# Four gather passes of a graph kernel: merged TensorE signals, 24 row slots and a lag of four in the first pass

**Profile.** The page is one execution under the profiler, slowest core; times in us unless marked ns, Lnnn a source line. Parts: engine busy times, 40 slices in busy tenths (PEclk is TensorE's granted clock), DMA queues, the critical chain, the costliest instruction groups (busy, mean ns, idle before and its releaser), DMA issues. The chain is left out here.

```text
span 4836.1 us, 63807 instructions
## 1 busy us (share of the span) xinstructions
PE 3229.8 (67%) x16322; PEld 2127.0 (44%) x16322; DVE 2726.1 (56%) x7959; ACT 1887.8 (39%) x5899; POOL 2043.5 (42%) x2072
## 2 busy tenths in 40 slices
PE   1111037888888679994788877848888889655553
PEld 1111013444456457762454544636556655333332
DVE  9980015777763322224878785438777765433335
ACT  0000013545545412222666664126666656322222
POOL 1777724666630000004555550035555510366663
PEclk9999998999998789996888888979998989766665
DMA  4320015666640223346666661056666633333333
GB/s 135 106 77 3 3 45 170 201 203 200 202 114 0 51 83 116 119 139 202 177 177 178 176 174 53 33 162 186 181 171 170 180 86 131 123 91 92 92 93 76
DMA packets 294419, 601.10 MB, mean 124 GB/s; under 512 B 62357, under 2 KB 163369, under 8 KB 293225
## 3 DMA queue, kind: packets, MB, share of 16 engines
q0 software_dynamic: 132464, 386.82, 28.5%
q1 hardware_dynamic: 161657, 210.77, 13.2%
HBM read 486.99 MB, written 110.44 MB: 124 GB/s over the span
## 5 line engine op out<-in xcount | busy, mean ns | idle before, releaser
L1315 POOL DMA_INDIRECT a_rows<-table,met x568 | 543.5, 957 | 1247.4 <-POOLq L626 795.9
L2184 POOL DMA_INDIRECT rows_in<-table,met x416 | 414.7, 997 | 455.2 <-SPq L2238 266.6
L831 POOL DMA_INDIRECT rows_in<-table,met x416 | 404.9, 973 | 354.9 <-PE ps L915 120.5
L2207 PE MATMUL ps<-rows_in,hot_w 128*128 128x256 f32 x832 | 339.3, 550 | 278.4 <-ACT hot_w L2196 128.0
L587 POOL DMA_INDIRECT records<-rec,rows x391 | 417.0, 1067 | 213.6 <-issue 118.6
L2235 DVE TENSOR_TENSOR acc<-acc,ps 128x256 f32 x416 | 174.8, 420 | 370.4 <-remote 184.6
L2207 PEld LDWEIGHTS ps<-rows_in,hot_w 128*128 128x128 f32 x832 | 197.3, 263 | 420.4 <-issue 213.0
L1785 PE MATMUL ps<-a_rows,a_hot 128*128 128x260 f32 x1136 | 340.8, 429 | 46.5 <-DVE acc L1791 40.8
L1791 DVE TENSOR_TENSOR acc<-acc,ps 128x520 f32 x416 | 287.4, 691 | 128.6 <-PE ps L1785 108.3
L2196 ACT ACTIVATE hot_w<-hot,met 128x128 f32<-128x128 f32 x416 | 160.0, 399 | 453.3 <-remote 199.0
L1315 POOL DMA_INDIRECT xs<-table,met x264 | 253.1, 959 | 196.8 <-PE ps L1785 69.1
(11 more groups left out here) (385 smaller groups left out, 7102.8 us busy)
## 6 DMA issues: line engine op xcount, KB each, us to landing
table<-stage SPq DMA_DIRECT2D x75, 1024.0 KB, 4.5
a_dst_row<-slot_rows SPq DMA_DIRECT2D x104, 256.0 KB
dst_row<-slot_rows SPq DMA_DIRECT2D x52, 256.0 KB
rows_in<-table,met POOLq DMA_INDIRECT x832
by_dst<-lo_rows SPq DMA_DIRECT2D x24, 512.0 KB
by_dst<-dst_rows SPq DMA_DIRECT2D x24, 512.0 KB
a_rows<-table,met POOLq DMA_INDIRECT x568
table<-stage SPq DMA_DIRECT2D x25, 260.0 KB, 2.0
```

The lines of the kernel that those rows point to most:

```text
L831: e.indirect_dma_start(self.rows[:, n % self.RING, 0:2 * D], None, self.table, bass.IndirectOffsetOnAxis(ap=self.b.met[:, n, R_SRC:R_SRC + ...
L1315: e.indirect_dma_start(self.row(n, 0, self.width), None, self.table, bass.IndirectOffsetOnAxis(ap=b.met[:, n, self.word:self.word + 1], ax ...
L2184: e.indirect_dma_start(self.rows[:, n % self.RING, :], None, self.table, bass.IndirectOffsetOnAxis(ap=self.b.met[:, n, R_REL:R_REL + 1], a ...
L2207: e.matmul(b.ps[:, n % self.BANKS, 0:D], self.hot_w[:, n % GRP_H, :], self.rows[:, n % self.RING, :], start=True, stop=True).then_inc(self ...
```

**Starting point.**

| | before |
|---|---|
| median of 3 runs | 4819.23 us (4816.66 to 4827.83) |
| profiled execution | 4837.86 us, its span 4836.1 us |
| busy PE, DVE, ACT, POOL | 67%, 56%, 39%, 42% |
| mean granted TensorE clock | 0.863 |
| gather pass of layer 0 | sums start between 784.8 and 1410.8 us |
| gather pass of layer 1 | in the stretch 2190 to 2945 us |
| gather pass of layer 2 | in the stretch 3205 to 3935 us |
| gather pass of layer 3 | sums start between 4186.3 and 4787.5 us |

**Computes.**

```python
# layer 0: messages weighted by an edge network
edge_delta = jnp.tanh(_gelu(att_in @ att_W1 + att_b1) @ att_W2 + att_b2)
edge_weight = 1.0 + edge_scale * edge_delta
messages = messages * edge_weight
agg = jax.ops.segment_sum(messages, dst, num_segments=n_nodes)
...
# layers 1 and 2: attention with a softmax over the edges of a destination (4 and 8 heads)
m = jax.ops.segment_max(score, col_idx, num_segments=n)
ex = jnp.exp(score - m[col_idx])
denom = jax.ops.segment_sum(ex, col_idx, num_segments=n)
alpha = ex / denom[col_idx]
agg = jax.ops.segment_sum(alpha[..., None] * msg_edge, col_idx, num_segments=n)
...
# layer 3: one matrix per relation, edges weighted by a number
msg = h[edge_src] * edge_norm[:, None]
agg = jax.ops.segment_sum(msg, seg, num_segments=R * N)
```

**Change tried.** In the first three passes the semaphores `fetched`, `turned` or `hot_out`, and `summed` become one, `turns`, raised once per step by TensorE's last matmul of that step. The sums move: in layer 0 they now stand before the fetch of the step, in layers 1 and 2 behind the transposes and the fetch. In layer 0 the ring has 24 slots in place of 16, and the sums run four steps behind. In layer 3 `summed` is raised per four chunks, and the ring of weighted one-hots has eight places in place of four.

```diff
 class Messages:
-    RING = LANES * HALVES
+    RING = 24
+    LAG = 4
...
+    def fetched(self, p):
+        return p + 1
+
+    def turned(self, g):
+        return 2 * g + 3
+
+    def summed(self, n):
+        return n // 2 + self.LAG + 2
...
-            last.then_inc(self.fetched, 1)
-
-        fetch(0)
-        for t in range(self.PAIRS + 3):
-            if t + 1 < self.PAIRS:
-                fetch(t + 1)
+            return last
+
+        fetch(0).then_inc(self.turns, 1)
+        for t in range(self.PAIRS + self.LAG):
...
-                last.then_inc(self.turned, 1)
-            if t < 3:
-                continue
-            for n in (2 * (t - 3), 2 * (t - 3) + 1):
+            for n in (2 * (t - self.LAG), 2 * (t - self.LAG) + 1) if t >= self.LAG else ():
...
-                e.matmul(b.ps[:, 4 + n % 4, 0:D + ET], self.hot_w[:, n % self.AHEAD, :],
-                         self.rows[:, n % self.RING, D:2 * D + ET], start=True, stop=True).then_inc(self.summed, 1)
+                last = e.matmul(b.ps[:, 4 + n % 4, 0:D + ET], self.hot_w[:, n % self.AHEAD, :],
+                                self.rows[:, n % self.RING, D:2 * D + ET], start=True, stop=True)
+            if t + 1 < self.PAIRS:
+                last = fetch(t + 1)
+            last.then_inc(self.turns, 1)
...
-            e.wait_ge(self.summed, n + 1)
+            e.wait_ge(self.turns, self.summed(n))
...
-                e.wait_ge(self.fetched, t + 1)
+                e.wait_ge(self.turns, self.fetched(t))
...
-            if t >= 4:
-                add(2 * (t - 4))
-                add(2 * (t - 4) + 1)
+            if t > self.LAG:
+                add(2 * (t - self.LAG - 1))
+                add(2 * (t - self.LAG - 1) + 1)
...
 class Attend:
+    FIRST_ROUND = tuple(range(7)) + (13, 15)
+
+    def turn(self, k):
+
+        return self.t0 + (sum(f <= k for f in self.FIRST_ROUND) if k < WIN else len(self.FIRST_ROUND) + k - WIN + 1)
+
+    def summed(self, n):
+        return self.turn(n + WIN + 1)
+
+    def fetched(self, w, j):
+        return self.turn(max(0, w * WIN + j - 1))
+
+    def hot_out(self, g):
+        return self.turn(g * GRP_H + WIN - GRP_H + 1)
...
-                n = WIN * (w - 1) + i
+                n, last = WIN * (w - 1) + i, None
+                if n % GRP_H == 1 and 0 <= n // GRP_H + 1 < NCH // GRP_H:
+                    last = turn_hot(n // GRP_H + 1)
+                if w < NW and i < 7:
+                    last = fetch_pair(w, i + 1)
+                if i == 15 and w + 1 < NW:
+                    last = fetch_pair(w + 1, 0)
                 if n >= 1:
-                    total(n - 1)
-                if n % GRP_H == 1 and 0 <= n // GRP_H + 1 < NCH // GRP_H:
-                    turn_hot(n // GRP_H + 1)
-                if w < NW and i < 7:
-                    fetch_pair(w, i + 1)
-                if i == 15 and w + 1 < NW:
-                    fetch_pair(w + 1, 0)
+                    last = total(n - 1)
+                if last:
+                    last.then_inc(self.turns, 1)
...
 class Relations:
-        self.hot, self.hot_w = sb("hot3", [P, 2, GRP_H, P]), sb("hot_w3", [P, GRP_H, P])
+        self.hot, self.hot_w = sb("hot3", [P, 2, GRP_H, P]), sb("hot_w3", [P, 2, GRP_H, P])
...
-                e.wait_ge(self.summed, self.c0 + n - self.RING + GRP_H)
+                e.wait_ge(self.summed, (n - self.RING) // GRP_H + 1)
...
-            if n >= GRP_H:
-                e.wait_ge(self.summed, self.c0 + n - GRP_H + 1)
+                if n >= 2 * GRP_H:
+                    e.wait_ge(self.summed, n // GRP_H - 1)
...
+            if n % GRP_H == GRP_H - 1:
+                last.then_inc(self.summed, 1)
...
-            e.wait_ge(self.summed, self.c0 + m + 1)
+            e.wait_ge(self.summed, m // GRP_H + 1)
```

More of the change, by code:

```diff
@@ L46 @@
 R_SRC, R_REL, R_DST, R_TYPE, R_W, R_KEY = range(6)
+RING = 36
 GRP_T = 8
@@ L151, in __init__ @@
         self.ticks, self.node_steps = self.sem("ticks"), None
-        self.arrived = [[self.sem(f"rows{h}{j}") for j in range(LANES)] for h in range(HALVES)]
-        self.past = 0
+        self.arrived = [self.sem(f"slot{k}") for k in range(RING)]
+        self.past = [0] * RING
         self.stored, self.stores = [self.sem(f"stored{j}") for j in range(TL)], 16
         self.s_met = self.sem("records_on_chip")
-        self.weighted, self.summed, self.added = (self.sem(f"sum_{n}") for n in ("weighted", "summed", "added"))
+        self.weighted, self.added = (self.sem(f"sum_{n}") for n in ("weighted", "added"))
         self.met = sb("met", [P, NCH, REC], I32)
@@ L812, in __init__ @@
         self.b, self.acc, self.table, self.parts, self.w, self.slot_rows = b, acc, table, parts, w, slot_rows
-        self.arrived = [s for half in b.arrived for s in half]
-        self.before = b.past
-        b.past += -(-NCH // self.RING)
+        self.arrived, self.before = b.arrived, b.past
+        b.past = [n + len(range(k, NCH, self.RING)) for k, n in enumerate(b.past)]
+        b.past[self.RING:] = self.before[self.RING:]
         self.rows = sb("rows_in", [P, self.RING, 2 * D + ET])
@@ L821, in __init__ @@
         self.row_in = [sem("row_in0"), sem("row_in1")]
-        self.hot_t_made, self.fetched, self.joined, self.active = sem("hot_t_made"), sem("fetched"), sem("joined"), sem("active")
-        self.dotted, self.scaled, self.turned, self.kinds = sem("dotted"), sem("scaled"), sem("turned"), sem("kinds")
-        self.weighted, self.summed, self.added = b.weighted, b.summed, b.added
+        self.hot_t_made, self.joined, self.active = sem("hot_t_made"), sem("joined"), sem("active")
+        self.dotted, self.scaled, self.kinds = sem("dotted"), sem("scaled"), sem("kinds")
+        self.turns, self.weighted, self.added = sem("turns"), b.weighted, b.added
+    def fetched(self, p):
[4 more added lines that the diff above has]
+        return n // 2 + self.LAG + 2
     def gpsimd(self, e):
@@ L829, in gpsimd @@
             if n >= self.RING and n % 2 == 0:
-                e.wait_ge(self.summed, n - self.RING + 2)
+                e.wait_ge(self.turns, self.summed(n - self.RING + 1))
             e.indirect_dma_start(self.rows[:, n % self.RING, 0:2 * D], None, self.table,
@@ L860, in scalar @@
                 e.wait_ge(self.scaled, 2 * g + 2)
-                e.wait_ge(self.turned, g + 1)
+                e.wait_ge(self.turns, self.turned(g))
             for n in (2 * (t - 2), 2 * (t - 2) + 1):
                 if n >= self.AHEAD:
-                    e.wait_ge(self.summed, n - self.AHEAD + 1)
+                    e.wait_ge(self.turns, self.summed(n - self.AHEAD))
                 e.mul(self.hot_w[:, n % self.AHEAD, :], self.turned_hot(g)[:, n % GRP_H, :],
@@ L926, in turned_hots @@
             if g >= 2:
-                e.wait_ge(self.fetched, (g - 1) * GRP_T // 2)
-                e.wait_ge(self.turned, (g - 1) * GRP_T // GRP_H)
+                e.wait_ge(self.turns, self.fetched((g - 1) * GRP_T // 2 - 1))
+                e.wait_ge(self.turns, self.turned((g - 1) * GRP_T // GRP_H - 1))
             e.tensor_scalar(self.hot_t[:, g % 2, :, :], self.dst_row[:, g % 2, :, :], b.part_f[:, :], None, ALU.is_equal
@@ L947, in vector @@
         e.memset(self.acc[:, :, :], 0.0)
-        for t in range(self.PAIRS + 4):
+        for t in range(self.PAIRS + self.LAG + 1):
             if t % 4 == 1 and t // 4 + 1 < NCH // GRP_T:
@@ L952, in vector @@
                 for n in (2 * t, 2 * t + 1):
-                    e.wait_ge(self.arrived[n % self.RING], 16 * (self.before + n // self.RING + 1))
-                e.wait_ge(self.fetched, t + 1)
+                    e.wait_ge(self.arrived[n % self.RING], 16 * (self.before[n % self.RING] + n // self.RING + 1))
+                e.wait_ge(self.turns, self.fetched(t))
                 if t >= 3:
@@ L1127, in layer0 @@
         return rows
-RING = 36
 WIN = 16
@@ L1145, in __init__ @@
         self.ends = b.dram("chunk_ends", [3, NCH])
[L1146 to L1150, removed]
+        self.arrived, self.before = b.arrived, b.past
+        b.past = [n + 2 * len(range(k, NCH, RING)) for k, n in enumerate(b.past)]
         self.passes, self.sems = 0, {}
@@ L1240, in __init__ @@
         self.c0, self.w0, self.g0 = seg.passes * NCH, seg.passes * NW, seg.passes * NCH // GRP_T
+        self.t0 = seg.passes * (len(self.FIRST_ROUND) + NW * WIN + 1)
         seg.passes += 1
@@ L1262, in __init__ @@
         self.row_in, self.mask_in = [sem("row_in0"), sem("row_in1")], [sem("mask_in0"), sem("mask_in1")]
-        self.hot_t_made, self.fetched, self.hot_out = sem("hot_t_made"), sem("fetched"), sem("hot_out")
+        self.hot_t_made, self.turns = sem("hot_t_made"), sem("turns")
         self.scored, self.product = b.sem(f"{name}_scored"), b.sem(f"{name}_product")
@@ L1268, in __init__ @@
         self.hot_made, self.weighed, self.weighed_v = sem("hot_made"), sem("weighed"), sem("weighed_v")
-        self.summed, self.added, self.rescaled = sem("summed"), sem("added"), sem("rescaled")
```

(68 more changed lines are left out.)

**Outcome.** Change in run time: +2.4%.

| | before | after |
|---|---|---|
| median of 10 runs | 4827.83 us | 4951.39 us |
| ratio, with its 95% interval | | 1.0245 (1.0215 to 1.0274) |
| profiled execution, span | 4837.86, 4836.1 us | 4951.73, 4949.9 us |
| layer 0, first gather to last addition | 653.4 us | 659.1 us |
| layer 1, first gather to last addition | 761.9 us | 812.6 us |

The kernel is slower by 2.45%. Of the 114 us between the two spans, 50.7 + 55.6 us lie in the two attention passes, and nothing was won in the first and the last pass.

A forecast was written before the change was run, and what follows sets the result against it. A loop of TensorE, VectorE and ScalarE was taken to set the first pass, and a ring of four to bind the last. Gains 50 + 45 + 10 = 105 us, 4819 - 105 = 4714 us, range 4620 to 4815 us.

The forecast's parts named there:

- an addition waits for a fetch pair that it did not need: Attention passes: merged signals and sums after the fetch delay additions; between 25 us gained and 25 us lost expected in each.
- 5 us won in each pass: Two attention passes: the net gain taken in each, 10 us together, within 25 us gained to 25 us lost.
- the strongest way to a slower time: Attention passes: fetches exposed between addition and next sum, 250 us lost against 95 won, about 4975 us; slower 0.13.
- 50 us expected: First pass: lag of four and 24 slots take back 50 of GpSimd's 120.5 us idle for slots.
- GpSimd's gather rate: First pass: 1.20 us per gather, 501 us for 416 in a 630 us pass, bounding the gain at 120 us.
- 45 us expected: Last pass: eight buffers and one signal per four chunks win 45 us of at most 77 us.
- The ring of four one-hots: Last pass: it binds TensorE and ScalarE in bursts, TensorE idling 128.0 us and ScalarE 188.3 us.

**Why the prediction was wrong.**

**The cause.** The change moved each step's sum, in the two attention passes, behind that step's transposes and fetch. That costs some 100 of the 124 us between the medians. With the sums first again, and the single signal kept, the kernel took 4839.0 us as against 4951.4 us; with the sums ahead of the fetch alone, 4855.9 us; with separate signals but the sums left behind the fetch, 4955.9 us. So it is the place of the sums, not the merging of the signals, and most of it is the fetch. The transposes ahead of the sum cost some 20 us in layer 1: with the sums ahead of the fetch alone its pass took 782.9 us, as against 761.9 before and 768.8 with the sums first.

**Where it bites.** Both orders hold the same matmuls. Where the fetch costs time is behind the turn of a window of 16 chunks. There VectorE needs TensorE's transposed maxima (L1602), ends the window (L1504) and goes on with additions (L1808 in layer 2). From that end to the scan of the next window's scores (L1449), summed over 25 windows, layer 2 took 422.1 us before, 479.5 after and 406.6 with the sums first: its whole loss. In layer 1 it was 465.9 us before and 491.3 after, and another 23 us lie between that scan and the picked maxima (L1487), where transposes but no fetch stand ahead of a sum. Two excerpts from timelines of layer 2, TensorE's matmuls and VectorE's additions at such a turn. After the change:

```profile
3661.24 0.33 PE L1602 MATMUL ps<-ident,a_most 128*128 128x128 f32 x1 [1.54 <-DVE a_most L1495]
...
3662.16 0.27 DVE L1504 TENSOR_TENSOR a_below<-a_score,ps 128x128 f32<-128x128 f32 x1
3662.30 0.84 PE L1761 MATMUL ps<-a_parts,a_hot_t 128*128 x6 [0.73 <-issue]
...
3663.09 1.40 PE L1802 MATMUL ps<-a_rows,a_hot 128*128 128x260 f32 x4
...
3664.49 2.08 PE L1802 MATMUL ps<-a_rows,a_hot 128*128 128x260 f32 x4
...
3664.64 0.70 DVE L1808 TENSOR_TENSOR acc<-acc,ps 128x520 f32 x1 [1.18 <-PE ps L1802]
```

With the sums first:

```profile
3583.25 0.33 PE L1602 MATMUL ps<-ident,a_most 128*128 128x128 f32 x1 [1.54 <-DVE a_most L1495]
...
3583.42 1.05 PE L1802 MATMUL ps<-a_rows,a_hot 128*128 128x260 f32 x4
...
3584.45 0.80 PE L1761 MATMUL ps<-a_parts,a_hot_t 128*128 x6
...
3585.20 1.11 PE L1802 MATMUL ps<-a_rows,a_hot 128*128 128x260 f32 x4
...
3585.39 0.70 DVE L1808 TENSOR_TENSOR acc<-acc,ps 128x520 f32 x1
```

The fetch starts 1.06 and 1.20 us after the transposition, so at nearly the same moment in both. But the sum of that step, whose operands are ready, starts 0.17 us after the transposition with the sums first, in the very gap ahead of the fetch, and 1.85 us after it when it must queue behind the fetch. Over the 26 windows the medians of that delay are 0.17 us in layer 2 before, 1.85 us after, and 0.17 us both with the sums first and with the sums ahead of the fetch alone; in layer 1 they are 0.21, 2.31, 0.20 and 0.25 us. The fetch at that place begins with reading tile numbers into registers on TensorE's queue; that this fills the 0.73 us of "issue" is argued from the code, not tried.

**What the clock adds.** In the excerpt after the change TensorE idles 1.54 us ahead of the transposition and 0.73 us behind it, and from about 3663.8 us on its granted clock is the lower one; with the sums first, where the sum fills the gap behind the transposition, it stays high. The stretch that follows, after the change and with the sums first (the last three numbers of a row are the granted clock, the DMA share and GB/s):

```profile
3662.16:3674.00 11.84, 11.70 (x58) 8.61 (x59) 6.24 (x15) 7.14 (x29) 3.42 (x5) 0.57 0.47 140
```

```profile
3584.18:3594.00 9.82, 8.83 (x69) 6.88 (x68) 7.42 (x18) 7.75 (x31) 4.27 (x6) 1.00 0.76 216
```

At 0.57 TensorE spent most of the stretch at the lower of its two levels, 1.2 GHz: a chunk's sum takes 2.08 us in place of 1.11 us, and the addition shown waits 1.18 us for it. In the 8 us behind a window's end the clock in layer 2 was 0.81 on average before, 0.63 after, 0.91 with the sums first; in layer 1 it was 0.80, 0.64 and 0.89. Over whole passes (layers 1 and 2 after the change, then with the sums first; the numbers behind the length are the busy times of PE, PEld, DVE, ACT, POOL):

```profile
2269.00:3011.00 742.00, 551.06 (x2672) 344.46 (x2671) 549.61 (x1460) 470.52 (x1822) 359.54 (x380) 0.83 0.55 158
3306.00:4074.00 768.00, 622.66 (x3503) 447.94 (x3501) 566.79 (x1544) 471.99 (x1822) 367.30 (x380) 0.87 0.56 157
```

```profile
2267.00:2966.00 699.00, 549.95 (x2674) 334.97 (x2672) 547.08 (x1460) 469.28 (x1822) 359.87 (x380) 0.87 0.58 168
3261.00:3958.00 697.00, 575.63 (x3511) 417.98 (x3509) 563.97 (x1544) 471.99 (x1822) 368.75 (x380) 0.96 0.62 173
```

In layer 2, 47 of the 71 us between the two stretches are TensorE's own busy time, the same matmuls at a lower clock. In layer 1 its busy time is the same in both (551.06 and 549.95 us), so there the 43 us are idle time of TensorE, not slower matmuls. No run changed the clock alone, so its share is read from these rows and not tried.

**The attention passes.** The prediction named this mechanism, that an addition waits for a fetch pair that it did not need, but entered it as 5 us won in each pass and kept the loss as the strongest way to a slower time, at 4975 us (measured: 4951). This is the step that failed: the passes lost 50.7 and 55.6 us. That 4975 lies so near is luck, since it was made of 250 us lost and 95 us won. Its argument was that TensorE is busy most of such a pass and idles only 62.3 us ahead of its fetches; an average over the pass says nothing of the turn of a window, where TensorE waits for VectorE, VectorE for TensorE, and the order on the queue decides what fills the gap.

**The first pass: 50 us expected, none found** (653.4 to 659.1 us). The prediction bounded the gain by GpSimd's gather rate, 501 us in a pass of 630 us, and took the wait for slots as time to be won. It named TensorE in the loop that sets the pass, but did not count how long TensorE is busy. Before and after, the pass from its first sums on:

```profile
784.00:1413.00 629.00, 545.58 (x2871) 306.52 (x2869) 489.89 (x1642) 317.36 (x824) 389.48 (x400) 0.95 0.68 196
```

```profile
794.00:1420.00 626.00, 550.07 (x2865) 291.55 (x2864) 490.52 (x1647) 318.05 (x825) 385.60 (x392) 1.00 0.67 193
```

TensorE is busy 545.6 of 629 us before and 550.1 of 626 us after: that leaves it 83 and 76 us, not the 120.5 us that GpSimd waited for slots. That GpSimd waits for slots because TensorE empties them no faster, and that 24 slots only put the wait off, is argued from these rows; no run gave TensorE less to do. The trace shows a small gain and its price: from the first to the last addition the pass got 6.4 us shorter (626.5 to 620.1 us), but the first addition came 39.1 us behind the first gather in place of 27.0 us. That the fetch came later was not what spoiled it: with the fetch first and semaphores of its own the pass still took 663.3 us.

**The last pass: 45 us expected, none found** (611.7 to 612.0 us). The ring of four one-hots was read as the bind, from ScalarE's 188.3 us of waiting for TensorE. With eight places the rows put only 34.6 us of its waits down to TensorE's sums, but ScalarE did not get free: its idle time went from 439.4 to 477.6 us, of which 329.1 us (199.0 before) end by an event that the profile can't name. By the code what ScalarE waits for there is still TensorE's signal that frees places in the ring, and that signal comes up to 16 us after the matmuls that it reports have ended in the trace; such late signals are in the kernel before too (last section). So the step that failed here is the reading of ScalarE's wait as too small a ring. The stretches of over 0.6 us in which none of the four engines works add up to some 34 us before and 66 us after. With 32 row slots they add up to some 69 us, and the pass takes 623.4 us. What makes the signals late stays open.

**Merging the signals** was worth nothing that can be measured. In the old order 4834.9 us with separate signals stand against 4839.0 us with one, in the new order 4955.9 against 4951.4 us (the last of these timed apart from the other three). The Trainium skill, page "TensorE: Matmul & The Clock Gate", section "The cost: per-tile semaphore tail", counts 26.3 ns for each increment behind a packed group of matmuls. An estimate from it: an attention pass raised 416 + 208 + 104 = 728 signals for sums, fetches and transposes and now raises 426, so 302 fewer would give 8 us. The runs here show no such gain; 8 us would lie within their scatter.

**What to carry to other kernels.**

On an engine that works its queue in order, put the work that is ready ahead of the work that must still be prepared or waited for, above all at the point where two engines wait for each other: here sums that had been first in their step cost some 100 us once they stood behind transposes and a fetch. Read a loop's price at its turn, in the timeline, and not from an engine's idle share of the pass. And before a wait for buffers is counted as a gain, look at whether the engine that empties them has time left.

**What the runs showed of the hardware.**

In the last pass TensorE's signals reach their readers long after the end that the trace gives for the matmul. The kernel after, one such standstill:

```profile
4613.94 0.67 PE L2223 MATMUL ps<-rows_in,hot_w 128*128 128x256 f32 x2 [0.56 <-issue]
...
4618.58 3.75 PE L2223 MATMUL ps<-rows_in,hot_w 128*128 128x256 f32 x8 [3.97 <-ACT hot_w L2212]
...
4626.85 0.95 POOL L2200 DMA_INDIRECT rows_in<-table,met  x1 [0.30 <-issue]
4630.68 1.28 ACT L2212 ACTIVATE hot_w<-hot,met 128x128 f32<-128x128 f32 x4 [11.50 <-remote]
4630.79 1.55 DVE L2253 TENSOR_TENSOR acc<-acc,ps 128x256 f32 x3 [10.07 <-remote]
4630.85 0.94 POOL L2200 DMA_INDIRECT rows_in<-table,met  x1 [3.06 <-remote]
4631.36 1.19 PE L2223 MATMUL ps<-rows_in,hot_w 128*128 128x256 f32 x2 [9.03 <-ACT hot_w L2212]
```

ScalarE, VectorE and GpSimd go on together, at 4630.7 to 4630.9 us, and TensorE only after ScalarE. By the code and the count of instructions up to here, all three wait for the same value of one semaphore, the signal of the matmuls of chunks 216 to 219. In the trace the last of these is the row at 4613.94 us and ends at 4614.6 us, 16 us earlier; even the next group's matmuls, which nobody waits for yet, end at 4622.3 us. It recurs about every 29 us and 20 chunks, with 16 slots and with 32. The kernel before, with a signal for each chunk, has it too: the addition of chunk 15 begins at 4223.1 us, 16.4 us after its matmul's end in the trace, with VectorE idle ahead of it. The Trainium skill, page "Perfetto Trace Analysis", section "Tensor Engine Instruction (MATMUL, LD_WEIGHTS)", says that a matmul's end is computed by the profiler, and that its signal goes out only when PSUM has acknowledged the writes. That allows for a later signal; the trace agrees so far, but nothing here says why it can take 16 us. No transfer of instructions falls into the standstill shown: the nearest begin at 4607.8 and 4641.1 us. No run tried another cause.
